# Cross attention's projections and energies in high and low parts

## The edit

The context `cx` and the projection weights `xw` are split into high parts (ScalarE) and low parts (GpSimd) at the end of head 9, and the biased projections `xqk` in head 12. TensorE forms the 4 matmuls of the projections and the 4 of the energies by `product()`, three matmuls each. The new tiles lie in room that is free at that time. TensorE waits for the low parts (`s_cin_lo`, `s_cq_lo`) where it waited for the loads and for `s_cq`.

```diff
+SPLIT_CROSS = 9
...
-        xqk = place("xqk", [P, 2, S], F32)
+        xqk, xqk_hi = place("xqk", [P, 2, S], F32), place("xqk_hi", [P, 2, S], F32R)
+        cursor[0] = others_at
+        xqk_lo = place("xqk_lo", [P, 2, S], F32R)
+        cursor[0] = xe_at
+        cx_hi, cx_lo = place("cx_hi", [P, CC, S], F32R), place("cx_lo", [P, CC, S], F32R)
+        cursor[0] = xn_at
+        xw_hi, xw_lo = place("xw_hi", [P, CC, 2, P], F32R), place("xw_lo", [P, CC, 2, P], F32R)
...
 # GpSimd
+            def lo_of_cross_inputs():
+                pool.wait_ge(s_cin_hi, 1)
+                lo(cx_lo[:, :, :], cx[:, :, :], cx_hi[:, :, :], s_cin_lo)
+                pool.wait_ge(s_cin_hi, 2)
+                lo(xw_lo[:, :, :, :], xw[:, :, :, :], xw_hi[:, :, :, :], s_cin_lo)
+
+            def lo_of_cross(qk):
+                pool.wait_ge(s_cq_hi, qk + 1)
+                lo(xqk_lo[:, qk, :], xqk[:, qk, :], xqk_hi[:, qk, :], s_cq_lo)
...
                 if s // G + 2 < NG:
                     lo_of_value_weights(s // G + 2, s % G)
+                if s == SPLIT_CROSS:
+                    lo_of_cross_inputs()
+                if s == H - 4:
+                    lo_of_cross(0)
+                    lo_of_cross(1)
                 if s in FIRST_WEIGHTS[:2]:
                     lo_of_ffn(0, FIRST_WEIGHTS.index(s))
...
 # TensorE, cross_project(qk)
+                pe.wait_ge(s_cin_lo, 2)
                 for c in range(CC):
-                    pe.wait_ge(s_cin[c], 32)
-                    last = pe.matmul(bank[PROJECTED[qk]][:, :], xw[:, c, qk, :], cx[:, c, :], start=c == 0, stop=c == CC - 1)
+                    last = product(bank[PROJECTED[qk]][:, :], xw_hi[:, c, qk, :], xw_lo[:, c, qk, :],
+                                   cx_hi[:, c, :], cx_lo[:, c, :], c == 0, c == CC - 1)
...
 # TensorE, cross_energies(t)
-                pe.wait_ge(s_cq, 2)
+                pe.wait_ge(s_cq_lo, 2)
                 needs(pe, s_cexp, t - 1)
-                pe.matmul(bank[CROSS[t]][:, :], xqk[:, 0, t * P:(t + 1) * P], xqk[:, 1, :], start=True, stop=True).then_inc(s_ce, 1)
+                rows = slice(t * P, (t + 1) * P)
+                product(bank[CROSS[t]][:, :], xqk_hi[:, 0, rows], xqk_lo[:, 0, rows],
+                        xqk_hi[:, 1, :], xqk_lo[:, 1, :], True, True).then_inc(s_ce, 1)
...
 # ScalarE, cross_copy(qk)
                 act.activation(xqk[:, qk, :], bank[PROJECTED[qk]][:, :], ACT.Identity, bias=xb[:, qk:qk + 1]).then_inc(s_cq, 1)
+                act.wait_ge(s_cq, qk + 1)
+                copy(xqk_hi[:, qk, :], xqk[:, qk, :], s_cq_hi)
+
+            def hi_of_cross_inputs():
+                for c in range(CC):
+                    act.wait_ge(s_cin[c], 32)
+                copy(cx_hi[:, :, :], cx[:, :, :], s_cin_hi)
+                act.wait_ge(s_pv, 2 * G)
+                copy(xw_hi[:, :, :, :], xw[:, :, :, :], s_cin_hi)
...
                     copy_values(*VALUES[s])
                 else:
                     hi_of_context(s)
+                if s == SPLIT_CROSS:
+                    hi_of_cross_inputs()
```

More of the change, by code:

```diff
@@ L138, in decoder_layer @@
         xn = place("xn", [P, 2, D], F32)
+        xe_at = cursor[0]
         xe = place("xe", [P, TT, S], F32)
@@ L252, in decoder_layer @@
         s_cp, s_cq, s_ce, s_cmax, s_cexp = sem("s_cp"), sem("s_cq"), sem("s_ce"), sem("s_cmax"), sem("s_cexp")
+        s_cin_hi, s_cin_lo, s_cq_hi, s_cq_lo = sem("s_cin_hi"), sem("s_cin_lo"), sem("s_cq_hi"), sem("s_cq_lo")
         s_cinv, s_cnorm, s_ct = sem("s_cinv"), sem("s_cnorm"), sem("s_ct")
```

## The program it belongs to

```python
x = x + self_attention(layernorm(x))       # 16 heads of 128, rope, causal; D = 512
# cross attention on ctx (4, 512, 256), Wq and Wk (128, 256)
query  = ctx @ Wq.T + bq                   # (512, 128) per sequence
key    = ctx @ Wk.T + bk
energy = query @ key.T                     # (512, 512)
x = x + softmax(energy).T-mix of layernorm(x)   # einsum('bln,bmn->blm', x_norm, attention)
x = x + ffn(layernorm(x))                  # MLP 4096, 4-bit weights with block scales, gelu gate
```

## Where the time went without the edit

| What | Value |
|---|---|
| Time, median of 3 runs (range) | 357.87 us (357.86 to 357.88) |
| Profiled execution's own time; span of its slowest core | 357.83 us; 355.8 us |
| TensorE matmul busy | 348.5 us, 98% of the span |
| VectorE, ScalarE, GpSimd busy | 312.6 us (88%), 201.1 us (57%), 83.0 us (23%) |
| TensorE's share of the chain that ended last | 87% |
| Granted TensorE clock | 1.0 on 7 cores, 0.999 on one |
| ScalarE copy to fp32r, 128x1024 and 128x512 | 1.06 us and 0.61 us |

### Its profile

How to read it: one execution, slowest core, us unless ns; L and a number is a source line. 1 busy time by engine, 2 the same in 40 slices (tenths; PEclk the granted TensorE clock), 3 DMA queues, 4 the chain that set the end, 5 groups by cost and what they waited for, 6 DMA issues and landing times.

```text
span 355.8 us, 5990 instructions; the slowest of 8 cores (354.8 to 355.8 us)
## 1 busy us (share of the span) xinstructions
PE 348.5 (98%) x2142; PEld 306.6 (86%) x2142; DVE 312.6 (88%) x634; ACT 201.1 (57%) x351; POOL 83.0 (23%) x57
## 2 busy tenths in 40 slices
PE   8999999999999999999999999999999999999996
PEld 8778788888888888887777689989999999999995
DVE  5898989889898788887799797999999999999973
ACT  3347566765576655754776746544555554455530
POOL 0053455423553224430568300000000000000000
PEclk9999999999999999999999999999999999999999
DMA  6997634446424465114101000101010101100001
GB/s 173 303 245 151 201 98 123 71 132 135 117 68 135 112 166 143 55 37 113 47 5 61 1 2 0 59 31 31 29 32 29 32 29 46 40 34 1 2 0 59
DMA packets 13853, 28.04 MB, mean 79 GB/s; under 512 B 1664, under 2 KB 4480, under 8 KB 13824
## 3 DMA queue, kind: packets, MB, share of 16 engines
q1 hardware_dynamic: 13824, 27.66, 28.6%
HBM read 27.13 MB, written 0.52 MB: 78 GB/s over the span
## 4 chain that ended last, share of the span: by engine, by line
PE 87%; DVE 6%; DMA 3%; issue 2%; SPq 1%; ACT 1%; DVEq 0%
PE bank L449 22%; PE bank L450 22%; PE bank L451 22%; PE bank L536 3%; DMA wv_raw<-wv_in 3%; PE bank L583 2%; PE bank L711 2%; PE bank L564 2%; PE bank L565 2%; PE bank L567 2%; DVE w_f L1189 1%; PE bank L599 1%; PE bank L588 1%; PE bank L578 1%; PE bank L579 1%
## 5 line engine op out<-in xcount | busy, mean ns | idle before, releaser
L802 ACT ACTIVATE w_hi<-w_f 128x1024 fp32r<-128x1024 f32 x48 | 50.9, 1061 | 42.9 <-DVE w_f L1189 41.9
L450 PE MATMUL bank<-xT,w_hi 128*128 128x256 f32 x240 | 67.5, 281 | 0.0
L449 PE MATMUL bank<-xT,w_hi 128*128 128x256 f32 x240 | 67.5, 281 | 0.0
L451 PE MATMUL bank<-xT,w_lo 128*128 128x256 f32 x240 | 67.4, 281 | 0.0
L404 POOL TENSOR_TENSOR wh_lo<-wqk_raw,wh_hi 128x1024 fp32r<-128x1024 f32 x15 | 36.0, 2402 | 109.0 <-ACT wh_hi L802 90.8
L1198 DVE TENSOR_TENSOR w_lo<-w_f,w_hi 128x1024 fp32r<-128x1024 f32 x46 | 54.6, 1213 | 0.5 <-ACT w_hi L802 0.5
L449 PEld LDWEIGHTS bank<-xT,w_hi 128*128 128x128 f32 x240 | 45.3, 189 | 0.5
L450 PEld LDWEIGHTS bank<-xT,w_hi 128*128 128x128 f32 x240 | 45.2, 188 | 0.5
L451 PEld LDWEIGHTS bank<-xT,w_lo 128*128 128x128 f32 x240 | 45.4, 189 | 0.0
L449 PE MATMUL bank<-xT,wh_hi 128*128 128x256 f32 (+1 forms) x132 | 44.1, 334 | 0.5 <-DVE wh_lo L1072 0.3
L451 PE MATMUL bank<-xT,wh_lo 128*128 128x256 f32 (+1 forms) x132 | 44.2, 335 | 0.0
(11 more groups left out here) (153 smaller groups left out, 808.9 us busy)
## 6 DMA issues: line engine op xcount, KB each, us to landing
wqk_raw<-wqk_in SPq DMA_DIRECT2D x16, 512.0 KB, 3.7
wv_raw<-wv_in SPq DMA_DIRECT2D x16, 256.0 KB, 6.5
wo_raw<-wo_in SPq DMA_DIRECT2D x16, 256.0 KB, 4.4
scales_gu<-scales_gu_in SPq DMA_DIRECT2D x16, 256.0 KB, 3.2
packed<-codes_in SPq DMA_DIRECT2D x15, 192.0 KB, 5.9
x<-x_in SPq DMA_DIRECT2D x2, 256.0 KB, 3.0
x_others<-x_in SPq DMA_DIRECT2D x2, 256.0 KB, 9.5
rope_t<-rope_in SPq DMA_DIRECT2D x1, 512.0 KB, 9.9
```

Of the source, the lines that this page charges most:

```text
L449: pe.matmul(dst, hi, rhi, start=first, stop=False)
L450: pe.matmul(dst, hi, rlo, start=False, stop=False)
L451: return pe.matmul(dst, lo, rhi, start=False, stop=last)
L802: act.activation(dst, src, ACT.Copy).then_inc(done, 1)
```

## Measured

Slower: a run takes 1.2% more time than it did.

The changed kernel takes 362.12 us (median of 4 runs, 361.61 to 362.18); the kernel before took 357.87 us. The ratio is 1.0118, with a 95% interval of 1.0104 to 1.0131: slower by 4.25 us. The forecast was 359.6 us, with a range from 358.5 to 360.4 us. The profiled execution of the changed kernel took 362.13 us and its slowest core has a span of 360.2 us (355.8 before). Medians are over all executions of a kernel; ratios and intervals leave out the few of 375 us or more, in which two to four cores ran at a granted clock of 0.82 to 0.92.

What follows compares the result with a forecast made beforehand. TensorE, busy 98% of the span, was taken as the bound. Standing 2.4 us later at the first energies, less 0.45 given back, made 2.0 us, a few tenths perhaps absorbed: 359.6 us, range 358.5 to 360.4.

Steps and rivals of the forecast that it cites:

- The step that failed: Head 12 to the energies: TensorE stands 2.4 us later, less 0.45 given back by the energies is 2.0 us.
- the length of the wait and its cause: Head 12: GpSimd's splits queue behind head 14's weights; low parts ready about 177.9 us, where first energies began at 175.52.
- the cost of head 9: Head 9: ScalarE's copies, about 1.6 us, delay the context's high part about 1.0 us; TensorE waits about 0.65 us.
- the saving: Four projections and four energies: three matmuls, 0.70 us, replace one plain float32 matmul, 0.86; 0.15 us each, 1.2 in all.
- the 0.45 forecast: Energies: four give back 0.15 us each, the last perhaps not, as TensorE waits for ScalarE right behind it.
- Some tenths: Waits around head 15: a few tenths of a us of the loss may be absorbed there.
- The strongest way to the other side: Head 12: GpSimd reaches the split in time, or later slack hides the wait; whole 1.2 us comes through: 356.7 us.

## Review

### Why the prediction was wrong

The direction was right, and the size was wrong: 359.6 us was forecast, and 362.12 was measured.

**The main cause of the loss** is TensorE's wait of 2.26 us for GpSimd in head 12, where the low parts of the projections stand in GpSimd's queue behind two splits of head 14's weights. On a core that kept its clock it takes 36.46 us there from the scores of head 10 to the first energies, and 34.04 with the projections split and the energies left plain: the wait costs 2.42 us, and behind it TensorE runs at half its clock for about 3.5 us, which costs another 1.50. With the query's low part moved ahead of both splits of weights, the key's ahead of the second, and all of the added work kept, the kernel took 359.17 us instead of 362.12. With the energies left as plain float32 matmuls and only the projections split, it took 357.71 us, as before. So the loss comes with the energies' part of the change, and most of it (2.95 of 4.25 us) is that wait and what follows from it.

**The step that failed: the wait was priced by its length alone.** The forecast let TensorE stand 2.4 us later and run on at its old rate; it had no term for the clock. In the trace, behind the idle 2.26 us, the granted clock is 0.51 from 178.5 to 182 us on the slowest core, the level of 1.2 GHz, and matmuls of 512 columns are 0.43 us apart instead of 0.23. From the first to the second energies it takes 8.17 us there, and 6.67 on a core that kept its clock: 1.50 us more. In the profiled execution this happened on 5 of 8 cores (clock 0.994 or 0.995; spans 359.0 to 360.2, against 357.5 to 358.1 of the others), and the time is that of the slowest. In three further executions it happened on 4, 3 and all 8. With 9 useless matmuls laid into the wait, all cores kept their clock and the kernel took 360.01 us, though the energies started as late. That is inside the forecast's range of 358.5 to 360.4. The Trainium skill (TensorE: Matmul & The Clock Gate, "What's actually happening") describes a gate that passes TensorE's clock at half rate when the engine has been idle and at full rate when it is busy; the trace agrees, with 0.51 after the wait and 1.00 before and after.

**Held: the length of the wait and its cause.** The forecast had GpSimd start its splits behind the weights and TensorE, the delay from head 9 included, 2.4 us later at the first energies. On core 5 the head 9 loss (0.68) and the stretch to the first energies (1.82) make 2.50 us.

**Held: the cost of head 9.** ScalarE's two copies were forecast to hold up the context's high part and cost TensorE 0.65 us; 0.68 was measured, in every trace with the copies at that place. Moved into ScalarE's idle time, they cost nothing there (2.34 us instead of 3.03 between the value copy and the scores), but GpSimd's splits then fell beside two VectorE steps of head 10, and 0.38 us was lost again.

**Roughly held, but of no use: the saving.** A plain float32 matmul of 512 columns was priced at 0.86 us and three matmuls on parts at 0.70. The four projections do save 0.60 us (34.04 instead of 34.64 us between the scores of head 10 and the first energies, with the energies left alone). But with the energies split this is swallowed by the wait. The energies give back 0.12 us up to the second ones, on every core that kept its clock, and 0.05 from there to the end (mean of the eight cores), not the 0.45 forecast. Some tenths were to be absorbed around head 15; the trace shows nothing of that. Without the fall of the clock the terms are 0.68 + 1.82 - 0.17 = 2.33 us, or 360.2; the kernel with the wait filled took 360.01.

**The strongest way to the other side did not come.** The whole 1.2 us was to come through if the waits vanished. In the best variant, with GpSimd's queue reordered, the copies in ScalarE's idle time and the query's split kept away from VectorE, the kernel took 357.91 us beside 357.71 of the kernel before. On core 5 the projections save 0.60 us and the energies 0.13, and against that stand 0.38 lost in head 10, where GpSimd's splits slow VectorE, 0.27 at a wait for the key's low part, and 0.32 in head 13 and behind.

**What stays open.** From the slowest core before to the slowest core after, the measured terms are 0.69 + 1.84 + 1.36 = 3.9 us of the 4.4 by which the span grew. The other 0.5 lies ahead of the changed work: the slowest core reached head 9 at 139.05 us, against 138.55 for the slowest one before. It is also part of the 2.5 us that the forecast fell short by, beside the 1.50 of the clock. In the execution in which all 8 cores lost their clock the kernel took 361.61 us, 1.60 above the one with the wait filled; in the other three the distance is 2.1. Within one execution the cores of the kernels here differ in reaching head 9 by 0.5 to 2.5 us, the most in the one with the wait filled (137.3 to 139.8), and no run tells whether the change has a part in it.

### What to carry to other kernels

A wait put onto an engine that bounds the kernel must be priced with its clock as well: if TensorE is to stand idle about as long as here (2.26 us) in the middle of a busy stretch, take the half-rate stretch behind it from a trace, or assume that one of the 8 cores will have it; in the four executions here 3 to 8 of them did. A split of an operand adds a chain (copy, subtraction, semaphores) ahead of the product; when the product comes soon after its operand is made, as these energies do, that chain has to be set against the matmul passes it saves, and its place in each helper's queue decides. Before putting work onto an idle GpSimd, look at what VectorE does at that moment; a move that clears one wait can put the work beside another VectorE step, as it did in head 10.

### What the hardware showed that was not expected

A wait of 2.26 us was enough for the granted clock to fall to 0.51, but not on every core: with waits of 2.25 to 2.27 us on all 8, five lost their clock and three did not. The onset varies too: on core 1 the first energies' matmul was already slow, and on core 0 the third.

VectorE and GpSimd can hold each other up when both read from SBUF, one of the two on-chip memories (the other, PSUM, takes TensorE's results). VectorE's integer step on two such operands took 0.56 us alone and 1.48 beside a GpSimd subtraction of 1.30 us, and a 0.35 us step on one operand took 1.05 us beside the new split of head 9:

```profile
140.76 2.39 POOL L413 TENSOR_TENSOR cx_lo<-cx,cx_hi 128x1024 fp32r<-128x1024 f32 x1 [1.84 <-ACT cx_hi L829]
...
142.31 1.05 DVE L1189 TENSOR_SCALAR bits<-packed 128x384 int32<-128x384 int32 x1
...
143.11 1.41 POOL L413 TENSOR_TENSOR xw_lo<-xw,xw_hi 128x512 fp32r<-128x512 f32 x1
```

Not every such step is slowed: the one ahead of it, also on one operand and beside the same split, took its usual 0.54 us. GpSimd's subtraction behind them took 1.41 us, and 1.61 beside two VectorE steps on two operands, where the split of as many values took 1.27 to 1.31 elsewhere.

VectorE's reduction of the energies, which reads PSUM, kept its duration beside GpSimd's split of the FFN weights (0.69 us before and after). The Trainium skill (SBUF — State Buffer, "Who interferes with whom") says that a VectorE instruction with two inputs in SBUF contends with a GpSimd instruction that reads SBUF, that the port they share is an exclusive lock, and that issue order decides which of the two is blocked. The trace agrees for the integer step on two operands: it began 0.25 us after GpSimd's subtraction did and ended 0.43 us after that ended, about its own length, and when GpSimd's subtraction was held back until after it, it took 0.55 us.
